# A Mamba-2 layer with a parallel branch on one core: constant tiles for GpSimd's small steps, one VectorE operation for the low rows, and other orders in head and tail

**Trace summary.** The page is one execution under the profiler, slowest core; times in us unless marked ns, Lnnn a source line. Parts: engine busy times, 40 slices in busy tenths (PEclk is TensorE's granted clock), DMA queues, the critical chain, the costliest instruction groups (busy, mean ns, idle before and its releaser), DMA issues.

```text
span 777.4 us, 19526 instructions
## 1 busy us (share of the span) xinstructions
PE 753.1 (97%) x5412; PEld 631.0 (81%) x5412; DVE 716.3 (92%) x1594; ACT 673.6 (87%) x1715; POOL 647.5 (83%) x1221
## 2 busy tenths in 40 slices
PE   7889999999999999999999999999999999999995
PEld 6668888888888888888888888888888888888874
DVE  4679999999999999999999999999999999999996
ACT  5978889888998988999888898998898998889882
POOL 6575889888888888888988888888888898888784
PEclk9889999999999999999999999999999999999998
DMA  6000000000000000000000000000000000000000
GB/s 198 15 14 2 28 28 15 28 30 13 27 27 27 13 27 26 14 27 27 13 27 27 13 27 27 27 13 27 27 14 27 27 13 27 27 13 13 1 27 29
DMA packets 21418, 20.14 MB, mean 26 GB/s; under 512 B 2832, under 2 KB 20880, under 8 KB 21392
## 3 DMA queue, kind: packets, MB, share of 16 engines
q1 hardware_dynamic: 20176, 19.82, 7.7%
q10 hardware_dynamic: 1216, 0.02, 0.1%
HBM read 11.45 MB, written 8.39 MB: 26 GB/s over the span
## 4 chain that ended last, share of the span: by engine, by line
PE 69%; ACT 8%; DVE 8%; POOL 7%; issue 6%; POOLq 1%; DVEq 0%; ACTq 0%
PE ring L1744 28%; PE yoff_bank L1744 8%; PE yd_bank L1894 6%; PE yoff_bank L1872 5%; PE xt_bank L1882 5%; DVE u L849 4%; PE e_bank L1859 3%; PE xt_bank L1824 3%; PE yd_bank L1907 2%; PE yd_bank L1913 2%; ACT xdt L1478 2%; PE bg_bank L1834 1%; ACT L1461 1%; PE ring L1737 1%; POOL obuf L585 1%
## 5 line engine op out<-in xcount | busy, mean ns | idle before, releaser
L849 DVE SCALAR_TENSOR_TENSOR u<-ring,cw,u 128x256 f32<-128x256 f32 x558 | 260.8, 477 | 8.5 <-ACT u L1417 0.7
L1744 PE MATMUL ring<-xhl,wh 128*128 128x262 f32 x744 | 166.3, 315 | 2.0 <-ACT vabs L1409 0.9
L1744 PE MATMUL ring<-wh,xhl 128*128 128x512 f32 (+1 forms) x512 | 159.6, 372 | 0.3 <-DVE wl L1003 0.3
L1417 ACT ACTIVATE u<-ring,cb,cw 128x256 f32<-128x256 f32 x186 | 106.2, 572 | 53.3 <-PE ring L1744 49.7
L1744 PEld LDWEIGHTS ring<-xhl,wh 128*128 128x128 f32 x744 | 118.2, 189 | 35.9 <-DVE u L849 21.4
L1478 ACT ACTIVATE xdt<-xt_bank,dts 128x64 f32<-128x64 f32 x512 | 111.4, 333 | 1.4 <-PE xt_bank L1824 1.4
L1744 PE MATMUL ring<-xhl,wl 128*128 128x262 f32 x372 | 105.7, 284 | 0.0
L1744 PEld LDWEIGHTS ring<-wh,xhl 128*128 128x128 f32 x512 | 91.7, 191 | 16.8 <-issue 4.5
L871 DVE SCALAR_TENSOR_TENSOR lay<-e_bank,btg 128x512 f32<-128x512 f32 x124 | 85.0, 686 | 10.7 <-ACT e_bank L1461 9.2
L1744 PE MATMUL ring<-wl,xhl 128*128 128x264 f32 (+1 forms) x256 | 87.9, 343 | 0.0
L1461 ACT ACTIVATE e_bank<-e_bank 128x512 f32<-128x512 f32 x124 | 72.9, 588 | 2.7 <-PE e_bank L1859 2.1
(11 more groups left out here) (205 smaller groups left out, 2130.2 us busy)
## 6 DMA issues: line engine op xcount, KB each, us to landing
xin<-in_x_dram SPq DMA_DIRECT2D x32, 256.0 KB, 2.7
out_dram<-obuf SPq DMA_DIRECT2D x31, 256.0 KB, 2.2
lay<-in_w_in_dram SPq DMA_DIRECT2D x1, 776.0 KB, 5.1
lay<-in_w_in_dram SPq DMA_DIRECT2D x1, 512.0 KB, 9.7
wo<-in_w_out_dram SPq DMA_DIRECT2D x1, 512.0 KB, 5.8
lay<-in_f2t_dram SPq DMA_DIRECT2D x1, 256.0 KB, 6.5
lay<-in_f_dram SPq DMA_DIRECT2D x1, 256.0 KB, 8.7
lay<-in_f1t_dram SPq DMA_DIRECT2D x1, 256.0 KB, 8.9
```

The lines of the kernel that those rows point to most:

```text
L849: v.scalar_tensor_tensor(out=u[:, ct], in0=conv_bank(k, ct)[:, :, t:t + P], scalar=cw[:, ct, t:t + 1], in1=u[:, ct], op0=ALU.mult, op1=ALU ...
L1417: s.activation(u[:, ct], conv_bank(k, ct)[:, :, HALO:PH], ACT.Identity, bias=cb[:, ct:ct + 1], scale=cw[:, ct, HALO:TAPS]).then_inc(u_done ...
L1744: last = mul(out, a, c, start=first and i == 0, stop=i == n - 1)
```

**Starting point.**

- time, median: 779.72 us
- the profiled execution's time: 779.16 us
- its span: 777.4 us
- TensorE busy: 753.1 us (97%)
- VectorE busy: 716.3 us (92%)
- ScalarE busy: 673.6 us (87%)
- GpSimd busy: 647.5 us (83%)
- chain that ended last: TensorE 69%, ScalarE 8%, VectorE 8%, GpSimd 7%, issue 6%

**Task.**

```python
x = hidden_states                      # (2, 4096, 256), fp32
xn = layernorm(x)
# the attention branch: a state-space layer (8 heads of 64, state of 128, chunks of 64 in the reference)
z, xBC, dt = split(xn @ W_in)
dt = softplus(dt + dt_bias)
xs, B, C = split(silu(causal_conv(xBC, conv_w, conv_b)))   # 4 taps
y = ssd(xs * dt, dt * (-exp(A_log)), B, C) + xs * D        # scan along the sequence
y = y * silu(z)
y = y * rsqrt(mean(y * y) + 1e-5) * rms_w
h = xn + y @ W_out
a = (h - mean(h)) * rsqrt(var(h) + 1e-5) * ln_g + ln_b
# the other branch
f = tanh(xn @ weight @ aux_weight1 @ aux_weight2 + bias)
out = x + a + f
```

**Modification.** GpSimd's `tensor_scalar` operations in the two norms and in the even steps of the polynomial become `tensor_tensor` operations with tiles that hold the constant, and most of the empty increments in front of them go. `low_rows` becomes one operation over all rows up to `END`, with a column `is_low` that is 1 on the low blocks and 0 elsewhere; the rows outside the low blocks come out negated, and the tables `own` and `inner`, with which they are multiplied later, carry the sign. `apply_gate` waits for the square of the step before. The orders of head and tail are changed on all four compute engines; the order within the loop's pass is the same on each.

```diff
+                g.memset(eps[:, :], EPS).then_inc(s_const, 1)
+                g.memset(minus_one[:, :], -1.0).then_inc(s_const, 1)
...
             def constants_done():
                 pool.wait_ge(s_gp, 36)
                 pool.sem_inc(s_const, 1)
+                for term in range(LOG_TERMS - 2):
+                    g.memset(log_c[:, term], logc[term]).then_inc(s_const, 1)
...
             def layer_norm_scale(k):
                 pool.wait_ge(mv1_done, k + 1)
-                apart(pool)
-                g.tensor_scalar(ve1[:, :], mv1[:, :, 1], EPS, 1.0, ALU.add, ALU.mult).then_inc(ve1_done, 1)
+                if at_start(k):
+                    pool.wait_ge(s_const, 2)
+                g.tensor_tensor(ve1[:, :], mv1[:, :, 1], eps[:, :], ALU.add).then_inc(ve1_done, 1)
                 if begun(k - 1):
                     pool.wait_ge(xn_done, k)
-                    apart(pool)
-                g.tensor_scalar(shift1[:, :], mv1[:, :, 0], -1.0, None, ALU.mult).then_inc(minus1_done, 1)
+                g.tensor_tensor(shift1[:, :], mv1[:, :, 0], minus_one[:, :], ALU.mult).then_inc(minus1_done, 1)
...
                 elif i < 2 * LOG_TERMS - 1 and even:
-                    apart(pool)
-                    ins = g.tensor_scalar(pa[:, :], pa[:, :], logc[power], 1.0, ALU.add, ALU.mult)
+                    if at_start(k):
+                        pool.wait_ge(s_const, 3 + LOG_TERMS - 2)
+                    ins = g.tensor_tensor(pa[:, :], pa[:, :], log_c[:, power], ALU.add)
...
             def rms_scale(k):
...
-                apart(pool)
                 g.tensor_tensor(rr[:, :], ss[:, :], nhalf[:, :], ALU.pow).then_inc(rr_done, 1)
...
             # GpSimd, head
             def head():
                 ones_and_ident()
+                layer_norm_scale(0)
                 masks_and_pairs()
-                layer_norm_scale(0)
                 owners()
+                halo(1, 1)
                 constants_done()
                 layer_norm_scale(1)
                 z_low()
-                halo(1, 1)
...
             # VectorE
             def low_rows(k):
                 dve.wait_ge(sums_read, k + 1)
-                for at in (LO, 2 * LO):
-                    low = slice(at, at + Q * H)
-                    last = v.tensor_tensor(rows[low, :], bg_bank[low, 64:64 + P], rows[low, :].bitcast(F32), ALU.subtract)
-                last.then_inc(rows_done, 1)
+                v.scalar_tensor_tensor(out=rows[0:END, :], in0=bg_bank[0:END, 64:64 + P], scalar=is_low[0:END, 0:1],
+                                       in1=rows[0:END, :].bitcast(F32), op0=ALU.mult, op1=ALU.subtract).then_inc(rows_done, 1)
...
             def apply_gate(k, b, q):
...
+                if begun(k - 1):
+                    dve.wait_ge(ss_done[q], k)
...
             # VectorE, head
                 norm_stats(0, 0)
                 norm_mean_var(0)
+                conv_low(0)
+                dt_split()
+                conv_low(1)
+                low_part(0, 0)
                 right_masks()
                 members()
-                low_part(0, 0)
-                right_owners()
-                conv_low(0)
-                norm_stats(1, 1)
-                conv_low(1)
-                conv_low(2)
-                norm_mean_var(1)
-                dt_split()
-                tap(0, 2, 0)
-                tap(0, 2, 1)
+                norm_stats(1, 1)
+                norm_mean_var(1)
+                conv_low(2)
+                own_blocks()
+                right_owners()
                 f_low(0)
                 f_low(1)
...
             # ScalarE, head
-                small_loads()
                 norm_apply(0, 0)
                 conv_high(0)
+                conv_high(1)
+                conv_high(2)
                 high_part(0, 0)
+                small_loads()
+                first_table()
+                f_inner_out(0)
                 left_table(0)
+                f_inner_out(1)
                 left_table(1)
-                conv_high(1)
-                f_inner_out(0)
-                f_inner_out(1)
-                conv_high(2)
+                left_table(2)
...
             # TensorE, head
                 transpose_x(0, 0)
                 f_inner()
+                conv_project(0, 0, 0)
+                f_outer()
+                conv_project(0, 0, 5)
                 conv_project(0, 0, 2)
-                f_outer()
-                conv_project(0, 0, 1)
-                conv_project(0, 0, 5)
                 branch_project(0, 0, 0)
                 branch_project(0, 0, 1)
+                conv_project(0, 0, 1)
                 conv_project(0, 0, 4)
                 conv_project(0, 0, 3)
-                conv_project(0, 0, 0)
```

More of the change, by code:

```diff
@@ L130, in program @@
         own = sb("own", [P, GH])
+        is_low = sb("is_low", [P, 1])
+        sign = sb("sign", [P, 1])
         nhalf = sb("nhalf", [P, 2])
+        eps = sb("eps", [P, Q])
+        minus_one = sb("minus_one", [P, Q])
+        log_c = sb("log_c", [P, LOG_TERMS, Q * H])
         xin = sb("xin", [P, BUF, Q, D])
@@ L672, in head @@
                 softplus(0, 0, 11)
+                spread_rows(0)
+                state_weights(0, 0)
                 residual(0, 0)
-                residual_bias(0, 0)
-                spread_rows(0)
+                halo(2, 2)
+                mask_g(0, 0)
                 skip_x(0, 0, 0)
-                mask_g(0, 0)
+                residual(1, 1)
                 softplus(1, 1, 0)
-                state_weights(0, 0)
                 softplus(1, 1, 1)
@@ L692, in head @@
                 scale_x(0, 0, 0)
+                layer_norm_scale(2)
+                state_weights(1, 1)
                 mask_g(0, 1)
[L694 to L698, removed]
+                residual_bias(0, 0)
                 scale_x(0, 0, 1)
                 residual_bias(1, 1)
+                spread_rows(1)
+                skip_x(1, 1, 0)
+                mask_g(1, 0)
+                skip_x(0, 0, 1)
+                decay_state(1, 1, 1)
+                mask_g(1, 1)
                 decay_state(1, 1, 0)
                 scale_x(1, 1, 0)
-                mask_g(1, 0)
-                skip_x(1, 1, 0)
                 softplus(2, 2, 0)
-                mask_g(1, 1)
                 softplus(2, 2, 1)
@@ L717, in head @@
                 softplus(2, 2, 11)
-                decay_state(1, 1, 1)
+                scale_x(1, 1, 1)
                 rms_scale(0)
+                residual(2, 2)
                 layer_norm_scale(3)
-                residual(2, 2)
+                state_weights(2, 2)
+                halo(3, 0)
+                skip_x(1, 1, 1)
+                skip_x(2, 2, 0)
                 spread_rows(2)
[L723 to L727, removed]
+                decay_state(2, 2, 0)
                 last_norm_scale(0)
                 mask_g(2, 0)
-                halo(4, 1)
-                state_weights(2, 2)
-                decay_state(2, 2, 0)
+                residual_bias(2, 2)
                 output(0, 0)
@@ L735, in head @@
                 softplus(3, 0, 1)
+                scale_x(2, 2, 0)
                 softplus(3, 0, 2)
@@ L747, in tail @@
                 b0, b1, b2, b3 = n0 % BUF, n1 % BUF, n2 % BUF, n3 % BUF
+                layer_norm_scale(n0)
+                mask_g(n2, 1)
                 softplus(n1, b1, 9)
-                mask_g(n2, 1)
                 softplus(n1, b1, 10)
@@ L752, in tail @@
                 rms_scale(n3)
-                layer_norm_scale(n0)
-                residual(n1, b1)
                 spread_rows(n1)
                 decay_state(n2, b2, 1)
+                residual(n1, b1)
+                scale_x(n2, b2, 1)
+                skip_x(n1, b1, 0)
                 skip_x(n2, b2, 1)
-                scale_x(n2, b2, 1)
+                mask_g(n1, 0)
+                scale_x(n1, b1, 0)
+                residual_bias(n1, b1)
                 state_weights(n1, b1)
-                mask_g(n1, 0)
-                skip_x(n1, b1, 0)
-                scale_x(n1, b1, 0)
                 last_norm_scale(n3)
+                mask_g(n1, 1)
                 decay_state(n1, b1, 0)
                 softplus(n0, b0, 0)
+                skip_x(n1, b1, 1)
                 softplus(n0, b0, 1)
-                mask_g(n1, 1)
                 softplus(n0, b0, 2)
-                decay_state(n1, b1, 1)
                 softplus(n0, b0, 3)
@@ L964, in members @@
             def members():
-                dve.wait_ge(s_const, 1)
+                dve.wait_ge(s_const, 3)
+                v.memset(is_low[:, :], 0.0).then_inc(s_member, 1)
+                dve.wait_ge(s_member, 1)
+                v.memset(is_low[LO:2 * LO, :], 1.0).then_inc(s_member, 1)
+                v.memset(is_low[2 * LO:2 * LO + Q * H, :], 1.0).then_inc(s_member, 1)
                 for table, of, kind in ((member, "p (g j) -> p g j", ALU.add), (owner, "p (g j) -> p j g", ALU.add)):
@@ L969, in own_blocks @@
             def own_blocks():
```

(186 more changed lines are left out.)

101 lines of the change are left out of this document (41 added, 60 removed).

**After the run.** The kernel now needs 2.3% less time.

The kernel after takes 760.02 us, the one before 779.88 us in the same comparison: a ratio of 0.9768 (95% interval 0.9741 to 0.9795), 19.9 us less. The forecast was 776.9 us, within 773.0 to 780.5. The profiled execution's span is 759.1 us (before 777.4), 18.3 us less.

What follows compares the result with a forecast made beforehand. The prediction took TensorE to bound the kernel wherever the loop runs. It summed 779.7 - 0.2 (loop) - 1.3 (first norm) - 1.0 (stall and clock) - 0.3 (tail) = 776.9 us, within 773.0 to 780.5.

Steps and rivals of the forecast that it cites:

- TensorE bounds the loop; the shorter operations lie on engines that it does not wait for, 0.2 us in all: Loop: TensorE is busy 99.83 of 100 us, so shorter GpSimd and VectorE steps give 0 to 0.5 us, 0.2 in the sum.
- At most the 0.17 us per 100 us that TensorE idles: Loop: upper limit on what shorter GpSimd steps can give back, about 1 us over the whole loop.
- VectorE's saved operation: Loop: one VectorE operation in place of two, 0.29 us less per step, on an engine TensorE does not wait for.
- GpSimd's 12 us of free time per 100 us: Loop, 400 to 500 us: GpSimd has 12 us free, so TensorE was taken not to wait for it.
- the clock's term: Head: a shorter stall later on, with a little less time at half clock, is worth perhaps 1 us.
- an earlier first norm: Head: GpSimd scales the first norm before masks and pairs; first transpose about 2 us earlier, 1.3 us counted as gain.
- The forecast's 6.5 us for 40 us at 0.83: Head, 20 to 60 us: mean clock 0.83, some 6.5 us lost to half speed if all of it were work.
- The tail: End of kernel, 17.4 us: a chain of norms through three engines; fewer, shorter steps bring about 0.3 us.
- The slower case: Head: new orders make TensorE wait 2 us more, its clock falls for another 3.4 us; 784 us, no separate chance given.
- the loop's term: Loop: the 0.2 us subtracted in the forecast's sum for shorter GpSimd and VectorE steps.

**Why the prediction was right or wrong.**

The main cause of the 19.9 us is a loop pass that is 0.41 us shorter (23.00 to 22.60 us, 27 passes, 11.0 us of the span's 18.3 us). It comes from two waits of TensorE that lay one behind the other, and of which the change shortened both. The low rows in one VectorE operation alone took the pass to 22.96 us (776.5 us in all), GpSimd's shorter steps alone to 22.87 us (773.2 us), both together to 22.60 us (766.0 us, 0.9839 of the 777.1 us that the kernel before took beside it). The new orders of head and tail brought nothing in the loop (23.04 us with them alone). The second part is the head, 7.0 us, and nearly all of it is TensorE's clock.

- **"TensorE bounds the loop; the shorter operations lie on engines that it does not wait for, 0.2 us in all": wrong, and the step that failed.** The loop gave 11.0 us, not 0.2. The step took 99.83 us of busy matmuls in 100 us for full work. The weight loads stood beside it with 83.64 us, and their largest wait between 300 and 600 us was for VectorE's taps, 10.6 us in all and 3.6 us after. The Trainium skill says in "Perfetto Trace Analysis", section "Identifying the Most-Contended Engine", that the share of busy matmuls is no good measure of how close TensorE is to its limit, and that the share of busy weight loads is to be used instead, beside the work done against the peak. The trace agrees: from 300 to 600 us the matmuls' busy time rose from 299.12 to 299.64 us (0.2%), that of the weight loads from 251.72 to 256.59 us (1.9%), and the pass became 1.8% shorter.
- **"At most the 0.17 us per 100 us that TensorE idles": wrong for the same reason.** The gain was 1.8 us per 100 us.
- **What VectorE's saved operation is worth.** It was counted at 0.29 us and off the path. In front of the last two taps it is 0.35 us with the start of the operation, and it is on the path. Yet alone it gave only 0.05 us per pass: VectorE then waits for GpSimd's mask at the first weighting, and TensorE for that weighting (the wait of the exponents' weights between 300 and 600 us grew from 1.7 to 6.1 us). With the mask moved ahead of four small GpSimd steps, and no other help, the pass fell by 0.20 us more.
- **GpSimd's 12 us of free time per 100 us were no slack** for what stands behind the small steps in its order. Alone, its part gave 0.13 us per pass; with the low rows in one operation, it gave 0.36 us more than those did (22.96 to 22.60 us).
- **The head: the clock's term was mis-sized, 1.0 us for about 6.8.** Forecast were 2.3 us, 1.3 for an earlier first norm and 1.0 for a shorter stall with less time at half clock. Measured were 7.0 us up to TensorE's first matmul of `sums` for step 3, the landmark. The first transpose starts 2.5 us earlier (10.24 to 7.70 us), and 0.9 us of it are left at the first `sums` (28.48 to 27.60 us). TensorE stood at half clock from 10.6 to 14.0, 27.6 to 34.5 and 51.5 to 58.6 us before, and only from 15.6 to 19.0 us after (granted clock by slices of 1 us). Over the first 60 us the time lost by it is 8.6 us before and 1.8 us after, an estimate that takes each stretch's length times one less its mean granted clock, and that is a little high where TensorE idled. The difference is 6.8 of the 7.0 us, and leaves 0.2 us for all else, the earlier norm's 1.3 us included. (The forecast's 6.5 us for 40 us at 0.83 is 6.8 us by the same working.) In the table below, the landmark of eight kernels lies up to 7.9 us apart, and within 2.2 us once the lost time is taken off.
- **What made the clock stay up is only in part shown.** The wait of 2.7 us for a weighting, behind which the clock fell before, is in all six traces with the old orders of the head and in neither of the two with the new ones. Yet in two of the six, those with either shorter operation alone, the clock stayed at 1.00 behind it. Other executions bear out the direction: beside the experiments 26 of the kernel before had a mean granted clock of 0.985 to 0.993, the four of the kernel after 0.992 to 0.996. How much of the head's gain another set of executions would show stays open.
- **The tail: the sum right, its parts not.** Forecast 0.3 us, measured 0.4 us from `sums` of step 30 to the end (61.7 to 61.3 us). With the shorter operations and the old orders that stretch took 60.8 us, with the new orders alone 61.8 us: in these single traces the gain is the operations', and the orders brought none.
- **The slower case came by half.** It was a new wait of TensorE of 2 us and one more stretch at half clock. A new wait did come, 3.3 us for ScalarE up to 14.9 us, with half clock from 15.6 to 19.0 us behind it; it took the place of the wait for the first normalised rows (2.8 us, now 1.1) and its stretch at half clock. (The 784 us do not follow from the case's own terms: 2 and 3.4 us make 785.1 on top of 779.7, and 782.3 on top of the forecast.)
- **The range** of 773.0 to 780.5 us failed with the loop's term: with 11.0 us in place of 0.2 the same sum gives 766.1 us, and with 7.0 us in place of 2.3 for the head 761.4 us.

The granted clock of the head in the eight traces; "lost" is 20 us times one less the clock, summed over the three stretches, and the landmark is `sums` of step 3:

| kernel | 0 to 20 us | 20 to 40 | 40 to 60 | lost | landmark | landmark less lost |
|---|---|---|---|---|---|---|
| before | 0.91 | 0.83 | 0.83 | 8.6 us | 94.7 us | 86.1 us |
| low rows in one operation | 0.83 | 0.91 | 1.00 | 5.2 us | 91.4 us | 86.2 us |
| the same, one more VectorE operation behind them | 0.91 | 0.83 | 0.83 | 8.6 us | 95.6 us | 87.0 us |
| low rows in one operation, GpSimd's mask moved ahead | 0.83 | 0.91 | 0.91 | 7.0 us | 93.0 us | 86.0 us |
| GpSimd's shorter steps | 0.83 | 0.91 | 1.00 | 5.2 us | 90.6 us | 85.4 us |
| both shorter parts | 0.83 | 0.83 | 0.83 | 10.2 us | 95.0 us | 84.8 us |
| new orders alone | 0.91 | 0.91 | 1.00 | 3.6 us | 90.3 us | 86.7 us |
| after | 0.91 | 1.00 | 1.00 | 1.8 us | 87.7 us | 85.9 us |

The two stretches that answer for the last fall of the clock before, and its absence after, busy time by stretch:

```profile
52.00:59.00 7.00, 6.29 (x20) 4.73 (x20) 2.10 (x6) 3.20 (x6) 3.91 (x5) 0.55 0.16 37
```

```profile
49.00:56.00 7.00, 6.91 (x41) 4.91 (x41) 6.32 (x17) 5.55 (x15) 3.54 (x4) 1.00 0.00 1
```

**What to carry to other kernels.**

When matmuls are shown busy for all of a loop, read the weight loads' waits before calling an engine off the path: 0.24 us of stall in one pass were shown as no idle time at all here. Measure two small savings together as well as each alone, since 0.05 and 0.13 us made 0.41 us where one wait lay behind the other. A wait for two engines is put down to the one that seems last, so compare the ends of both: here the mask had ended 0.15 us after ScalarE's exponential that was named, with the low rows in one operation alone. And take off the time that each trace lost at half clock before you compare two heads: with one and the same order of the head it went from 5.2 to 10.2 us here.

**What the hardware showed beyond that.**

**A VectorE addition of two operands in SBUF took nearly three times as long beside a large GpSimd operation.** An addition of 16x192 elements was added to VectorE behind the low rows in one operation. In 8 of the loop's 27 passes it began before a GpSimd product of two 128x512 operands and took 0.41 or 0.42 us, while the product, which began during it, took 1.15 or 1.16 us. In the other 19 it began just after such a product, which took 1.04 or 1.05 us, and itself took 1.12 to 1.20 us. In one of these 19 it begins 0.11 us after the product and ends 0.21 us after it (403.71 and 403.50 us):

```profile
402.46 1.04 POOL L537 TENSOR_TENSOR sdec<-state,exs 128x512 f32<-128x512 f32 x1
402.57 1.14 DVE L863 TENSOR_TENSOR spare<-mask 16x192 f32<-16x192 f32 x1
```

The Trainium skill states in "GPSIMD Engine Reference", section "Specifications", that GpSimd's SBUF interfaces are shared with VectorE and that VectorE instructions with two SBUF inputs contend there. The trace agrees: 0.41 us became 1.12 to 1.20 us. VectorE's low rows, which read one of their two large operands from PSUM, took 340 to 343 ns in all 32 steps of the kernel after; they are another operation, so this is no strict counterpart.

**A constant tile costs a little more than a scalar, and the time around the step less.** GpSimd's addition in the polynomial took 203 ns as `tensor_scalar` and 221 ns as `tensor_tensor`, but the wait ahead of it, 0.2 us in each of 96 cases before (18.7 us in all), is no longer in the trace. The one step of the polynomial that the change left as `tensor_scalar`, with its empty increment, still has it: 6.1 us in 31 cases. Whether the empty increment or the form of the operation caused that wait was not tried.
